# Moving the output transpose, splitting the scaling of k, and weighing into a head-by-query layout in a fused attention program

## The diff under test

In layer a's banded stage the output transpose moves from the end of TensorE's step to its start. In the projection stage VectorE no longer scales k: ScalarE scales four heads, one activation each, and GpSimd the other four in one multiply; the rotated tile gets a third buffer and the transposes come one step later. In the feed-forward banded stage the probabilities are divided before they are transposed, heads 0 to 3 by GpSimd and 4 to 7 by VectorE; the weighing takes the values as weights and the transposed probabilities as moving data and writes head by query, so that the four output transposes of a tile and ScalarE's copy of them fall away; VectorE copies the result for the projection. One step is added to the pipeline.

```diff
@@ layer a, banded stage, TensorE
             for i in range(NT + 3):
+                if 3 <= i:
+                    turn_out(i - 3)
                 if 1 <= i <= NT:
                     turn(i - 1, 2)
                     turn(i - 1, 3)
...
                 if 1 <= i <= NT:
                     weigh(i - 1)
-                if 3 <= i:
-                    turn_out(i - 3)
@@ projection stage
-        rot = m.sb("rot", [P, 2, 2 * F_INNER])
+        rot = m.sb("rot", [P, 3, 2 * F_INNER])
...
+            def scale_high(t, s):
+                wait(pool, k.rn_done, t + 1, base)
+                wait(pool, k.rot_done, t + 1, base)
+                wait(pool, k.turned, t - 1, base)
+                pool.tensor_tensor(kn[:, s, CUT:].rearrange("p (h d) -> p h d", d=F_HD),
+                                   rot[:, t % 3, F_INNER + CUT:].rearrange("p (h d) -> p h d", d=F_HD),
+                                   bc(g.rn[:, t, F_HEADS + LOW:], 2, F_HD), ALU.mult).then_inc(k.k_high, 1)
+
-            pipeline(pool, NT, [(norms, 3), (tables, 1)], tail=NT)
+            pipeline(pool, NT, [(norms, 3), (scale_high, 3), (tables, 1)], tail=NT)
...
-            pipeline(pe, NT, [(turn_y, 1), (project, 2), (turn_qk, 4)], tail=NT)
+            pipeline(pe, NT, [(turn_y, 1), (project, 2), (turn_qk, 5)], tail=NT)
...
+            def scale_low(t, s):
+                act.wait_ge(k.rn_done, t + 1 + base)
+                act.wait_ge(k.rot_done, t + 1 + base)
+                wait(act, k.turned, t - 1, base)
+                for h in range(LOW):
+                    cut = slice(h * F_HD, (h + 1) * F_HD)
+                    last = act.activation(kn[:, s, cut], rot[:, t % 3, F_INNER + h * F_HD:F_INNER + (h + 1) * F_HD],
+                                          ACT.Identity, bias=g.zcol[:, 0:1],
+                                          scale=g.rn[:, t, F_HEADS + h:F_HEADS + h + 1])
+                last.then_inc(k.k_low, 1)
+
-            pipeline(act, NT, [(take_y, 1), (take_qkv, 2), (keep, 4)], tail=NT)
+            pipeline(act, NT, [(take_y, 1), (take_qkv, 2), (scale_low, 4), (keep, 5)], tail=NT)
...
-            pipeline(dve, NT, [(sums, 2), (rotate, 2), (scale_k, 3)], tail=NT)
+            pipeline(dve, NT, [(sums, 2), (rotate, 2)], tail=NT)
@@ feed-forward banded stage
-                for h in range(H):
-                    cut = slice(h * F_HD, (h + 1) * F_HD)
+                for c in range(H // 2):
                     for w in range(2):
-                        values = vs[:, u % V_RING, cut] if w == 0 else g.V[:, u + 1, cut]
-                        last = pe.matmul(psO[half[w], cut], pts[:, h, w * W:(w + 1) * W], values, start=True, stop=True)
+                        at = c * P + w * W
+                        for b in range(2):
+                            h = 2 * c + b
+                            cut = slice(h * F_HD, (h + 1) * F_HD)
+                            values = vs[:, u % V_RING, cut] if w == 0 else g.V[:, u + 1, cut]
+                            last = pe.matmul(psO[half[b], at:at + W], values, pts[:, h, w * W:(w + 1) * W],
+                                             start=True, stop=True)
...
-            for i in range(NT + 2):
+            for i in range(NT + 3):
                 if i < NT:
                     score(i)
-                if 2 <= i:
-                    turn_out(i - 2)
+                if 3 <= i:
+                    project(i - 3)
+                if 2 <= i <= NT + 1:
+                    weigh(i - 2)
                 if 1 <= i <= NT:
                     turn(i - 1, 0)
                     turn(i - 1, 1)
...
+        @block.gpsimd
+        def _(pool):
+            for u in range(NT):
+                pool.wait_ge(k.recip, 2 * u + 1 + 2 * base)
+                pool.tensor_tensor(probs[:, u % 2, 0:4, :], probs[:, u % 2, 0:4, :], bc(rs[:, u % 2, 0:4], 2, P), ALU.mult)\
+                    .then_inc(k.evened_pool, 1)
...
+            def even(u):
+                dve.wait_ge(k.recip, 2 * u + 2 + 2 * base)
+                dve.tensor_tensor(probs[:, u % 2, 4:8, :], probs[:, u % 2, 4:8, :], bc(rs[:, u % 2, 4:8], 2, P), ALU.mult)\
+                   .then_inc(k.evened_dve, 1)
...
-            def norm(u):
-                dve.wait_ge(k.exped, 2 * u + 2 + 2 * base)
-                dve.reciprocal(rs[:, u % 2], sums[:, u % 2]).then_inc(k.recip, 1)
-                dve.wait_ge(k.recip, u + 1 + base)
+            def keep_out(u):
                 dve.wait_ge(k.weighed, u + 1 + base)
-                wait(dve, k.turned, u - 1, base)
-                dve.tensor_tensor(on[:, u % 2].rearrange("p (h d) -> p h d", h=H), psO[:].rearrange("p (h d) -> p h d", h=H),
-                                  bc(rs[:, u % 2], 2, F_HD), ALU.mult).then_inc(k.normed, 1)
+                wait(dve, k.projected, u, base)
+                dve.tensor_copy(ots[:].rearrange("p c n -> p (c n)"), psO[:]).then_inc(k.out_kept, 1)
...
-            for i in range(NT + 2):
+            for i in range(NT + 3):
+                if 1 <= i <= NT:
+                    invert(i - 1, 0)
+                if 2 <= i <= NT + 1:
+                    keep(i - 2)
                 if i < NT:
                     bias(i)
                 if 1 <= i <= NT:
-                    keep(i - 1)
-                if 2 <= i:
-                    finish(i - 2)
-                if 1 <= i <= NT:
-                    norm(i - 1)
+                    invert(i - 1, 1)
+                    even(i - 1)
+                if 3 <= i:
+                    finish(i - 3)
+                if 2 <= i <= NT + 1:
+                    keep_out(i - 2)
...
-            def keep_turned(u):
-                act.wait_ge(k.turned, u + 1 + base)
-                wait(act, k.projected, u, base)
-                act.copy(ots[:].rearrange("p c n -> p (c n)"), psW[:]).then_inc(k.turned_kept, 1)
```

More of the change, by code:

```diff
@@ L834, in __init__ @@
         self.rn_done = sem("rn_done")
-        self.k_scaled = sem("k_scaled")
+        self.k_low = sem("k_low")
+        self.k_high = sem("k_high")
         self.turned = sem("turned")
@@ L897, in f_qkv_phase @@
         H2 = F_HD // 2
+        LOW = F_HEADS // 2
+        CUT = LOW * F_HD
         @block.sync
@@ L942, in turn_qk @@
                 for j in range(4):
-                    pe.transpose(psR[:, 0, j * P:(j + 1) * P], rot[:, s, j * P:(j + 1) * P], g.ident[:])
-                pe.wait_ge(k.k_scaled, t + 1 + base)
+                    pe.transpose(psR[:, 0, j * P:(j + 1) * P], rot[:, t % 3, j * P:(j + 1) * P], g.ident[:])
+                pe.wait_ge(k.k_low, t + 1 + base)
+                pe.wait_ge(k.k_high, t + 1 + base)
                 wait(pe, k.k_kept, t, base)
@@ L998, in rotate @@
                 dve.wait_ge(k.rot_part, 3 * t + 3 + 3 * base)
[L999 to L1008, removed]
-            pipeline(dve, NT, [(sums, 2), (rotate, 2), (scale_k, 3)], tail=NT)
+                wait(dve, k.turned, t - 2, base)
+                dve.tensor_tensor(rot[:, t % 3, :], part_c[:], part_s[:], ALU.add).then_inc(k.rot_done, 1)
+            pipeline(dve, NT, [(sums, 2), (rotate, 2)], tail=NT)
 class BlockSems:
@@ L1022, in __init__ @@
         self.exped = sem("exped")
+        self.recip = sem("recip")
+        self.evened_pool = sem("evened_pool")
+        self.evened_dve = sem("evened_dve")
         self.transposed = sem("transposed")
@@ L1026, in __init__ @@
         self.weighed = sem("weighed")
[L1027 to L1030, removed]
+        self.out_kept = sem("out_kept")
         self.projected = sem("projected")
@@ L1056, in f_band_phase @@
         pts = m.sb("pts", [P, H, P])
-        on = m.sb("on", [P, 2, F_INNER])
         ots = m.sb("ots", [P, 4, P])
@@ L1091, in turn @@
             def turn(u, q):
-                pe.wait_ge(k.exped, 2 * u + q + 1 + 2 * base)
+                pe.wait_ge((k.evened_pool, k.evened_dve)[q], u + 1 + base)
                 wait(pe, (k.kept_dve, k.kept_act)[q], u, base)
@@ L1102, in weigh, with project @@
                 pe.wait_ge(k.kept_act, u + 1 + base)
-                wait(pe, k.normed, u, base)
+                wait(pe, k.out_kept, u, base)
                 pe.wait_ge(k.v_moved[u % V_RING], 32 * (u // V_RING + 1) + 32 * (NT // V_RING) * run)
-                for h in range(H):
-                    cut = slice(h * F_HD, (h + 1) * F_HD)
+                for c in range(H // 2):
                     for w in range(2):
-                        values = vs[:, u % V_RING, cut] if w == 0 else g.V[:, u + 1, cut]
-                        last = pe.matmul(psO[half[w], cut], pts[:, h, w * W:(w + 1) * W], values, start=True, stop=True)
+                        at = c * P + w * W
[5 more added lines that the diff above has]
+                                             start=True, stop=True)
                 last.then_inc(k.weighed, 1)
-            def turn_out(u):
-                pe.wait_ge(k.normed, u + 1 + base)
+            def project(u):
+                pe.wait_ge(k.out_kept, u + 1 + base)
```

(18 more changed lines are left out.)

## The program it belongs to

```python
# layer a, 16 heads of 8, window 64 with a bias by offset
attn = softmax(q . k * scale + rel_bias[offset])       # 65 keys around each query
win_out = sum over offsets of attn * v
# feed-forward block, per layer of 2: 8 heads of 64, window 64
qkv = shift_token(x) @ wqkv
q, k, v = split(qkv)
q, k = rotary_xpos(l2norm(q) * qs, l2norm(k) * ksc)
sim = where(mask, -max, (8 * q) @ k.T)                  # 64 queries see 64 + 64 keys
attn = softmax(sim)
o = attn @ v
x = x + o @ wo
...                                                     # gated MLP
```

## Where the time went without the edit

| what | value |
|---|---|
| median of 3 runs | 2679.17 us (2678.75 to 2681.18) |
| profiled execution, its time / span of the trace | 2680.15 us / 2678.3 us |
| TensorE (PE) busy | 2291.2 us (86%) |
| VectorE (DVE) busy | 1927.2 us (72%) |
| ScalarE (ACT) busy | 1678.4 us (63%) |
| GpSimd (POOL) busy | 1485.7 us (55%) |

### One profiled run, no edit

The page is one execution under the profiler, slowest core; times in us unless marked ns, Lnnn a source line. Parts: engine busy times, 40 slices in busy tenths (PEclk is TensorE's granted clock), DMA queues, the critical chain, the costliest instruction groups (busy, mean ns, idle before and its releaser), DMA issues. The chain is left out here.

```text
span 2678.3 us, 48960 instructions
## 1 busy us (share of the span) xinstructions
PE 2291.2 (86%) x18264; PEld 1230.5 (46%) x18264; DVE 1927.2 (72%) x2616; ACT 1678.4 (63%) x3473; POOL 1485.7 (55%) x866
## 2 busy tenths in 40 slices
PE   3676477886986899999999999999999946987697
PEld 1454236753773333333333333333333323874486
DVE  6655796579555687788777787778878469558755
ACT  3554156754872477777777677777777734874595
POOL 3000261046011498989998998899999956015402
PEclk9777688998896799999999999999999968998898
DMA  2100001100200000000000000000000010200111
GB/s 77 42 4 2 27 0 44 36 14 1 57 24 22 1 1 1 1 1 1 1 1 1 1 1 1 1 1 1 1 1 1 1 27 1 61 19 14 22 44 31
DMA packets 37698, 39.12 MB, mean 15 GB/s; under 512 B 14724, under 2 KB 26136, under 8 KB 37464
## 3 DMA queue, kind: packets, MB, share of 16 engines
q1 hardware_dynamic: 37464, 35.98, 5.5%
HBM read 15.52 MB, written 1.05 MB: 6 GB/s over the span
## 5 line engine op out<-in xcount | busy, mean ns | idle before, releaser
L1519 POOL TENSOR_TENSOR bh_acc<-bh_acc,bh_pt 128x1024 f32<-128x1024 f32 x448 | 1058.4, 2363 | 107.3 <-ACT bh_pt L1754 51.5
L1656 DVE TENSOR_REDUCE bh_mx<-bh_psM 128x2 f32<-128x1024 f32 x512 | 622.1, 1215 | 251.9 <-PE bh_psM L1552 251.9
L1754 ACT ACTIVATE bh_pt<-bh_psS 128x1024 f32<-128x1024 f32 x512 | 496.7, 1022 | 275.9 <-PE bh_psS L1567 275.1
L1579 PE MATMUL bh_psO<-bh_pt,bh_v 128*64 128x512 f32 x2048 | 495.8, 605 | 0.0
L1567 PE MATMUL bh_psS<-bh_qT,bh_kT 64*128 64x512 f32 x2048 | 484.2, 592 | 1.4 <-ACT bh_psS L1742 1.4
L1742 ACT COPY bh_psS<-bh_row 128x1024 f32<-128x1024 f32 x321 | 325.0, 1031 | 0.0
L1552 PE MATMUL bh_psM<-bh_kr,bh_qr 64*128 64x512 f32 x1024 | 269.4, 520 | 19.1 <-DVE bh_mx L1656 15.1
L1567 PEld LDWEIGHTS bh_psS<-bh_qT,bh_kT 64*128 64x128 f32 x2048 | 193.8, 186 | 142.3 <-issue 95.8
L1689 DVE COPY bh_psS<-bh_row 128x1024 f32<-128x1024 f32 x191 | 232.7, 1218 | 30.1 <-ACT bh_pt L1754 30.0
L1552 PEld LDWEIGHTS bh_psM<-bh_kr,bh_qr 64*128 64x128 f32 x1024 | 105.5, 187 | 306.3 <-issue 301.8
L1579 PEld LDWEIGHTS bh_psO<-bh_pt,bh_v 128*64 128x64 f32 x2048 | 124.4, 136 | 221.1 <-issue 202.8
(11 more groups left out here) (463 smaller groups left out, 4520.3 us busy)
## 6 DMA issues: line engine op xcount, KB each, us to landing
f_wqkv<-in_wqkv SPq DMA_DIRECT2D x6, 768.0 KB, 4.2
f00b_vs<-f_V SPq DMA_DIRECT2D x32, 128.0 KB, 2.3
f01b_vs<-f_V SPq DMA_DIRECT2D x32, 128.0 KB, 2.3
f10b_vs<-f_V SPq DMA_DIRECT2D x32, 128.0 KB, 2.3
f11b_vs<-f_V SPq DMA_DIRECT2D x32, 128.0 KB, 2.3
g_tab<-in_tables SPq DMA_DIRECT2D x1, 2048.0 KB, 10.0
f_w<-in_w SPq DMA_DIRECT2D x4, 341.0 KB
a_v<-a_v SPq DMA_DIRECT2D x8, 144.0 KB, 2.8
```

What stands on the lines that cost most here:

```text
L1519: pool.tensor_tensor(acc[:, j % 2], acc[:, j % 2], pt[:, n % RING], ALU.add).then_inc(k.summed, 1)
L1579: last = pe.matmul(psO[half[h], :], v[:, kt, gr * B_HD:(gr + 1) * B_HD], pt[:, n % RING, h, :], start=kt == 0, stop=kt == KEYS - 1)
L1656: dve.tensor_reduce(mx[:, j % 2, q, :, c], psM[:], axis=AX.X, op=ALU.max).then_inc(k.topped, 1)
L1754: act.activation(pt[:, n % RING], psS[:, 2 * (n % 2):2 * (n % 2) + 2, :], ACT.Exp).then_inc(k.exped, 1)
```

## Forecast, written ahead of the run

The prediction took TensorE as the busiest engine in both banded stages and VectorE in the projection; gains of 32, 36 and 24 us sum to 92 us, so 2588 us, range 2555 to 2630 us.

## Measured

New time over old: 0.9559, so faster.

The changed kernel takes 2560.41 us (median of 4 runs, 2559.6 to 2561.87) against 2678.96 us for the kernel before in the same job: 118.5 us less, a ratio of 0.9559 with a 95% interval of 0.9542 to 0.9575. The profiled execution spans 2557.8 us.

The account below looks back on a forecast made before the run.

Parts of the forecast that it names:

- the three terms of the forecast: Gains claimed: 32 us in layer a's band, 36 us in four projection stages, 24 us in four feed-forward bands.
- the projection, 36 us forecast: Four feed-forward projection stages: VectorE loses its scaling of k, some stretching stays; 0.6 us a tile, 9 us a stage.
- Layer a's band, 32 us forecast: Layer a's banded stage, once: output transpose at the step's head removes ScalarE's and TensorE's waits; 2 us a tile.
- The feed-forward band, 24 us forecast: Four feed-forward banded stages: four output transposes go, about 0.5 us net, an added step gives back some; 6 us a stage.
- The strongest way to the other side, 2711 us: Both feed-forward stages: GpSimd's multiplies hold VectorE up, some 8 us longer each, 64 us against 32 us gained; slower 0.04.

## Afterwards

### Why the prediction was right in its direction, and too small in its largest term

**The main cause.** The forecast was 2588 us in a range of 2555 to 2630 us; the time is 2560.41 us, near the fast end of the range. The kernel before took 2678.96 us. More than half of the gain, 63 of 118 us by the traces and 60.7 us when this part alone was put into the kernel before, comes from VectorE being rid of its scaling of k in the four projection stages. VectorE sets the pace there, and a tile went from 5.85 to 4.71 us. With the scaling simply left out and nothing put in its place, a tile took the same 4.71 us: the removed operation is the whole of the gain in the steady state, and the halves given to ScalarE and GpSimd fit beside it. Of the three terms of the forecast the largest was 27 us too small; the two others missed by 7 us each in opposite directions, and it is luck that these cancel. The steps of 5.75 us for the projection and 5.5 us for the band that the prediction worked with are a window's length over sixteen; the trace has 5.85 and 5.20 us.

**The term that was mis-sized: the projection, 36 us forecast, 63 us measured.** The prediction saw that the 1.22 us that VectorE spent on scaling k overlapped a multiply of GpSimd, and expected "some stretching to stay", so it took 0.6 us a tile. None stayed: the step fell by 1.14 us. The scaling's 1.22 us were 0.69 us of work, and the rest was waiting for GpSimd's multiply. With GpSimd's multiply for the rotation tables cut to 4 elements (most of each table stays that of an earlier tile), VectorE's scaling fell from 1.21 to 0.69 us and a tile from 5.85 to 5.32 us; the kernel took 2651.59 instead of 2678.9 us. Of the 1.14 us a tile, 0.53 us were thus the collision and 0.61 us the operation. The collision did not pass on to another operation. After the change GpSimd's multiplies start only behind the finished rotated tile, by their own dependence, and then meet VectorE's sum of squares and the first product of the rotation, whose left input comes from PSUM. Those stay at 1.22 us. The rotation's addition, the one operation of VectorE left in the stage that reads two SBUF tiles, is over by then.

The Trainium skill, in SBUF — State Buffer, section "Who interferes with whom", says that a VectorE instruction with two SBUF inputs contends with a GpSimd instruction that reads SBUF, that one with at most one SBUF input outside the 2-port modes does not, and that issue order decides which of the two blocks the other. This case agrees in both orders: with GpSimd first VectorE's 0.69 us became 1.21 us; with VectorE first by 0.05 us GpSimd's 1.04 us became 1.55 us; VectorE's sums and first product beside GpSimd's multiplies kept 1.22 us. One pair doesn't fit the first of these rules: the rotation's addition reads two SBUF tiles and ran for over 1 us beside GpSimd's power for the inverse norms (128x16, begun 1.76 us before it), and it kept its 1.23 us. What sets this pair apart no run here shows.

**A rival that falls: TensorE's clock.** The granted clock of the projection stage is 0.92 after the change and 0.87 before it. But the pace was VectorE's. In the kernel before, the same four matmuls took 3.45 us in one tile and 1.88 us in the next, and VectorE's step around them was 5.85 us both times:

```profile
2225.50 1.21 DVE L995 TENSOR_TENSOR f10q_part_c<-f10q_psX,f10q_tabw 128x1024 f32<-128x1024 f32 x1
...
2231.08 3.45 PE L932 MATMUL f10q_psX<-f_wqkv,f10q_hT 128*128 128x512 f32 x4
...
2231.35 1.21 DVE L995 TENSOR_TENSOR f10q_part_c<-f10q_psX,f10q_tabw 128x1024 f32<-128x1024 f32 x1
...
2236.80 1.88 PE L932 MATMUL f10q_psX<-f_wqkv,f10q_hT 128*128 128x512 f32 x4
...
2237.20 1.21 DVE L995 TENSOR_TENSOR f10q_part_c<-f10q_psX,f10q_tabw 128x1024 f32<-128x1024 f32 x1
```

**Layer a's band, 32 us forecast, 25 us measured.** The mechanism was right: TensorE's wait for ScalarE's copy went when the output transpose moved to the head of the step, and the move alone brought 22.5 us. But the term took 2 us in each of sixteen tiles, and the trace of the kernel before has this wait 13 times, 25.8 us in all. TensorE's waits over the stage (who waited for whom: us in total, times, longest) in the kernel before:

```profile
PE aw_psT L494 <- ACT aw_pts L597: 25.8, 13, 2.0
PE aw_psO L506 <- issue: 8.7, 9, 1.9
PE aw_psS L485 <- issue: 4.4, 4, 2.0
```

and in the kernel after:

```profile
PE aw_psO L506 <- issue: 17.0, 13, 2.3
PE aw_psS L485 <- issue: 11.5, 10, 1.6
...
PE aw_psT L494 <- issue: 2.0, 2, 1.2
```

The 25.8 us for ScalarE are gone, but idle time with no releaser that the profile shows grew from 13.1 to 30.5 us. Nearly all of it lies at every 256th instruction of TensorE, where it waits for its instructions (the last section has the count). In exchange TensorE's own work got shorter: for the same 4240 matmuls it is busy 95.4 us instead of 111.2 us at a granted clock of 0.88 instead of 0.74. The two nearly cancel, and so the gain came out close to the 25.8 us of the wait. In sum, of the 25 us about 16 us are less busy time and 9 us less idle time, while the prediction reckoned with idle time alone. How much of the gain the higher clock brought is not shown: in the five kernels that leave this stage as it was, TensorE was busy for 110.1 to 116.5 us at a clock of 0.70 to 0.77, and the last output copy began at 245.6 to 249.5 us, at 248.8 us in the one that was busy longest.

**The feed-forward band, 24 us forecast, 31 us by the traces and 28 us with this part alone.** TensorE's step shrank from 5.20 to 4.70 us, the 0.5 us net that the prediction took for the four output transposes. They had held 0.49 us of the step; the weighing held 1.08 us of it in the old form and in the new. Sixteen times 0.5 us is 8 us a stage, and a stage shortened by 7.7 us on average: the added step of the pipeline gave back next to nothing, where the prediction had kept 2 us for it.

**The strongest way to the other side, 2711 us,** was that GpSimd's multiplies hold VectorE up for their whole length. The mechanism exists, and it didn't act, because of where the multiplies stand. With GpSimd's division merely started together with VectorE's, the changed kernel lost 72.6 us of its 118.5 us: 1.15 us a tile, of which 0.51 us were the longer division and the rest its later start. The way round was not as the prediction had it, though: there it was GpSimd that waited, and TensorE behind it.

### What to carry to other kernels

Before sizing the gain of taking an operation off the engine that sets the pace, look for an operation of the same shape that ran undisturbed: 1.21 us at the median beside 0.683 us at the least told that nearly half was waiting, and both halves go when the operation goes. Count the disturbed ones too: 13 of 16 here. When GpSimd takes over work beside VectorE, place it by dependence under operations of VectorE that read PSUM or a single SBUF tile; GpSimd's division in the banded stage, started half a tile later and together with VectorE's, cost more than half of this change's gain. And before a wait of TensorE is priced, count how often it stands in the trace (13 times, where sixteen were reckoned), and after it is gone, look at what the engine waits for next: here its stops at every 256th instruction grew as the wait went.

### What the runs showed of the hardware that was not expected

Two multiplies of SBUF tiles on VectorE and GpSimd ran nearly one after the other, and whichever started second paid: 0.69 to 1.21 us for VectorE, 1.04 to 1.55 us for GpSimd. With GpSimd first the pair took 1.41 us from the first start to the last end, where the two lengths add up to 0.85 + 0.69 = 1.54 us; with VectorE first it took 1.60 us, where they add up to 0.69 + 1.04 = 1.73 us. The 0.85 us of GpSimd's multiply for the tables, against 0.73 us in the changed kernel, were not the scaling's doing: with the scaling left out they stayed at 0.85 us.

In layer a's band after the change TensorE stops about twice a tile, for 0.8 to 2.3 us in the middle of a run of matmuls, with no releaser that the profile shows; the stage's instruction queue moved 23 packets in 90 us (125 to 215 us), against 20 in the same window before. The places of these stops in the trace tell what they are. Between 100 and 225 us TensorE runs some 8290 instructions, weight loads and semaphore instructions counted, and the queue moves 32 packets of 16 KB, one for every 259 of them. 24 of the stops, 30.0 us together, lie whole multiples of 256 instructions apart, whether a weight load or a matmul comes next, and each ends 2.2 to 3.0 us after such a packet has started. So they are waits for the next block of instructions, by their places; no run took them away. In the kernel before, ten stops of 12.0 us together lay at such places.

The Trainium skill, in Runtime: NRT & Kernel Launch, section "Instruction fetch mechanics", calls the cost of crossing a block of instructions mostly hidden. In this stage of small matmuls it was not: 30.0 us of stops in a window of 131 us lie at such crossings.
